# A load of residual rows placed behind a z load, and root chains placed six units later, in a three-layer transformer kernel

**Trace summary.** The page is one execution under the profiler, slowest core; times in us unless marked ns, Lnnn a source line. Parts: engine busy times, 40 slices in busy tenths (PEclk is TensorE's granted clock), DMA queues, the critical chain, the costliest instruction groups (busy, mean ns, idle before and its releaser), DMA issues. The chain is left out here.

```text
span 1359.9 us, 23419 instructions
## 1 busy us (share of the span) xinstructions
PE 1332.6 (98%) x9216; PEld 773.3 (57%) x9216; DVE 1006.8 (74%) x2295; ACT 508.5 (37%) x1260; POOL 383.5 (28%) x304
## 2 busy tenths in 40 slices
PE   8999999999999999999999999999899999999998
PEld 6666666645666666666666666654344434434443
DVE  6444444278988888887888877849998799688684
ACT  4222222243333434333343333320001576666661
POOL 0000000021222222222222222213042396748481
PEclk9999999999999999999999999999999999999999
DMA  9555554541000221102201024336841000000001
GB/s 342 209 205 202 202 186 186 217 178 47 33 32 16 63 63 32 32 17 63 63 32 33 16 63 155 94 84 188 194 162 62 1 1 1 1 1 32 1 32 62
DMA packets 41765, 122.56 MB, mean 90 GB/s; under 512 B 4280, under 2 KB 6968, under 8 KB 34232
## 3 DMA queue, kind: packets, MB, share of 16 engines
q1 hardware_dynamic: 40488, 118.19, 25.8%
q10 hardware_dynamic: 1168, 2.88, 1.1%
HBM read 95.89 MB, written 25.17 MB: 89 GB/s over the span
## 5 line engine op out<-in xcount | busy, mean ns | idle before, releaser
L191 PE MATMUL psum<-xt_hi,hqk_hi 128*128 128x512 f16 x512 | 194.4, 380 | 1.7 <-PEq L215 1.7
L193 PE MATMUL psum<-xt_hi,hqk_lo 128*128 128x512 f16 x512 | 194.0, 379 | 0.0
L192 PE MATMUL psum<-xt_lo,hqk_hi 128*128 128x512 f16 x512 | 194.0, 379 | 0.0
L904 POOL TENSOR_TENSOR hd_rotated<-hd_products 64x512 f32<-64x512 f32 x32 | 40.4, 1262 | 422.3 <-DVE hd_products L1168 422.3
L1565 POOL TENSOR_TENSOR ff_part<-ff_part 128x512 f32<-128x512 f32 x88 | 129.9, 1478 | 83.1 <-DVE ff_part L1697 82.7
L1697 DVE SCALAR_TENSOR_TENSOR ff_part<-psum,gu_scale,ff_part 128x512 f32<-128x512 f32 x176 | 122.8, 742 | 36.7 <-PE psum L1591 31.1
L191 PE MATMUL psum<-hd_wv_hi,xt_hi 128*128 128x256 f16 x512 | 139.5, 273 | 0.0
L193 PE MATMUL psum<-hd_wv_hi,xt_lo 128*128 128x256 f16 x512 | 139.5, 273 | 0.0
L192 PE MATMUL psum<-hd_wv_lo,xt_hi 128*128 128x256 f16 x512 | 139.5, 273 | 0.0
L1590 PE MATMUL psum<-xt_hi,gu 128*128 128x512 f16 x352 | 134.2, 381 | 5.4 <-DVE ff_part L1697 4.8
L1591 PE MATMUL psum<-xt_lo,gu 128*128 128x512 f16 x352 | 134.1, 381 | 0.0
(11 more groups left out here) (196 smaller groups left out, 3072.2 us busy)
## 6 DMA issues: line engine op xcount, KB each, us to landing
xa_kv_t<-in_ctx_t_dram SPq DMA_DIRECT2D x16, 1024.0 KB, 5.5
xa_kv<-in_ctx_dram SPq DMA_DIRECT2D x16, 1024.0 KB, 4.9
w_rows<-in_head_weights_dram SPq DMA_DIRECT2D x10, 1024.0 KB, 8.1
z_scratch<-hd_z_hi SPq DMA_DIRECT2D x32, 256.0 KB, 2.7
z_scratch<-hd_z_lo SPq DMA_DIRECT2D x32, 256.0 KB, 3.4
hqk_lo<-z_scratch SPq DMA_DIRECT2D x8, 1024.0 KB, 8.4
w_rows<-z_scratch SPq DMA_DIRECT2D x8, 1024.0 KB, 8.4
xn<-in_x_dram SPq DMA_DIRECT2D x8, 512.0 KB, 3.8
```

The costliest lines, as they stand in the source:

```text
L191: pe.matmul(out, lh, rh, start=(first and i == 0), stop=False)
L192: pe.matmul(out, lh, rl, start=False, stop=False)
L193: last = pe.matmul(out, ll, rh, start=False, stop=(final and i == k - 1))
```

**Starting point.**

| what | value |
| --- | --- |
| median of three runs | 1357.62 us (1357.37 to 1358.47) |
| profiled execution, its own time | 1361.96 us |
| profiled execution, span | 1359.9 us |
| TensorE (PE) busy | 1332.6 us, 98% of the span |
| VectorE (DVE) busy | 1006.8 us, 74% |
| ScalarE (ACT) busy | 508.5 us, 37% |
| GpSimd (POOL) busy | 383.5 us, 28% |
| one matmul of 128x512, records start every | 0.22 us |
| first part of the root chain in the third tile (VectorE) | 1207.75 to 1210.80 us |
| second part of it | 1216.40 to 1219.46 us |
| row additions on VectorE in the third and fourth tile | 0.73 to 0.75 us each |
| DMA share from 965 to 975 us, data moved | 0.99 to 1.02, 179 to 204 GB/s |

**Task.**

```python
x = x + xattn(layernorm(x), ctx)             # cross attention
# second layer: 16 heads of 128
z = einsum('bnqk,bknd->bqnd', probs, V)
x = x + einsum('bqnd,ndm->bqm', z, W_O) + b_O   # "merge"; x before it is x1, after it x2
# third layer, weights of 4-bit codes with scales per group of 128
gate, up = split(einsum('bsh,oh->bso', layernorm(x), w_gu))
y = einsum('bsi,hi->bsh', silu(gate) * up, w_down)
x = x + y / sqrt(mean(y * y) + 1e-6)
```

**Modification.** In the merge phase the load of x1 of tile 2 is issued behind the second half of tile 2's z; before it was issued behind the first half. In feed-forward the two parts of the root chain go from units 5 and 7 to units 11 and 13, and the four row additions from units 9, 11, 13, 15 to 15, 17, 19, 21. The words given with the change also name x1 being turned in the cross attention; the diff has nothing of that.

```diff
@@ merge_phase, sync queue
                 sp.wait_ge(z_used[1], t)
                 load_z(t, 1)
                 if t == 2:
+                    load_x1(2)
                     load_x1(3)
                     load_down()
                 if t == NT - 2:
                     sp.wait_ge(z_stored, 16 * (HEADS_SMALL + 2 * NT * PAIRS))
                 sp.wait_ge(z_used[0], t)
                 load_z(t + 1, 0)
-                if t == 1:
-                    load_x1(2)
@@ ffn_phase, VectorE, side_work(t, u)
                 if t >= 2:
-                    if u == 5:
+                    if u == 11:
                         root_start(t - 2, 0, TT)
-                    if u == 7:
+                    if u == 13:
                         root_end(0, TT)
-                    if u in (9, 11, 13, 15):
-                        finish(t - 2, (u - 9) // 2)
+                    if u in (15, 17, 19, 21):
+                        finish(t - 2, (u - 15) // 2)
```

**Outcome.** New time over old: 0.9965, so close to no change.

The changed kernel takes 1352.82 us (median of 10, 1351.31 to 1356.29) against 1358.05 us for the kernel before (median of 10 on the same chip): 5.2 us less, ratio 0.9965, 95% interval 0.9955 to 0.9974. The profiled executions have spans of 1354.2 and 1359.9 us, 5.7 us apart. Each lies above its kernel's median: their own times are 1356.29 us, the slowest of the ten, and 1361.96 us.

The account below looks back on a forecast made before the run. The prediction took TensorE to bound the kernel at both places, the third tile's merge and feed-forward's third tile. It summed 1357.6 - 5 - 4 = 1348.6 us, range 1346.3 to 1353.5 us.

Parts of the forecast that it names:

- the load's term: Third tile's merge: issuing x1 behind the second half of z gains 5 us.
- That the root chain meets less work six units on: Feed-forward: there it meets only 0.7 us scalings; VectorE falls back 2 to 2.5 us in all, mostly carried by the banks.
- That feed-forward is worth 4 us: Feed-forward's third tile: 24 matmuls missing in 30 us, about 5.1 us; moving the root chain gains 4 us of it.
- That the load of x1 is worth 5 us: Third tile's merge: x1's megabyte beside z is 5 us of transfer at about 200 GB/s; moved, z lands about when wanted.
- The danger that the prediction named: Merge, feed-forward: x1 pair delays z's second half 5 us or more, root chain stalls TensorE unchanged; about 1360 us; slower 0.04.

**Why the prediction had the direction right and the gain too large.**

The forecast was 1348.6 us, a gain of 9.0 us, of which 5 us from the load and 4 us from feed-forward, with a range of 1346.3 to 1353.5 us. Measured were 1352.82 us against 1358.05 us: faster by 5.2 us, inside the range, near its upper end. Taken alone, the two moves measured 1.3 and 3.5 us by medians. That the total still lies in the range is owed to its upper end, which allowed for a gain of 4.1 us, and not to the load's term, whose cause was wrong.

The main cause of the gain is in feed-forward: 3.5 of the 5.2 us. In its third tile of rows VectorE had the fourth tile's layer norm chain and the first tile's root chain in neighbouring units, fell behind with the additions that free the banks, and TensorE waited 2.2 us at a stretch. With the root chains and row additions moved alone, the kernel took 1354.04 us against 1357.53 us, 3.5 us less; the longest wait fell to 0.4 us, and the third tile, from its own transposes to those of the fourth, took 69.0 instead of 73.4 us. With only the root chain put back into the changed kernel it took 1356.97 us, and the 73.4 us were back.

**That the root chain meets less work six units on: right.** The prediction put VectorE's arrears at its new place at 2 to 2.5 us and counted on the banks to carry most of it. One wait of 0.4 us is left there. Of the two readings of why it helps (away from the layer norm chain, or simply later), a run with the root chain in its old units and 2.3 us of the layer norm chain left out speaks for the first: its trace has 0.7 us of wait and 69.5 us for the third tile (its time, 1354.70 against 1357.34 us with a ratio of 0.9979 to 1.0001, isn't told from no change).

**That feed-forward is worth 4 us: right in mechanism, a little high.** The move alone measured 3.5 us. In profiles it is 4.4 us or 2.7 us, by whether the granted clock dips after the wait: the kernel before took 73.4 us for the tile with a 5 us stretch at clock 0.68; the kernel with only the load of x1 moved took 71.7 us with the same 2.2 us wait at clock 1.00. Full speed here is the level of 2.4 GHz, and the dips are parts of a stretch spent at 1.2 GHz.

**That the load of x1 is worth 5 us: the step that failed.** Moved alone it measured 1.3 us by medians (1356.23 against 1357.53 us, ratio 0.999, interval 0.9978 to 1.0002), which isn't told from nothing. Two things were wrong in it.

The first is the cause. The prediction blamed the megabyte of x1 that shared the DMA engines with z. But ScalarE's queue issues the last group of gate and up codes, 1408 KB, at 955.3 us, 3 us before z. With that load cut to an eighth, z landed in 5.8 us although x1 was still issued beside it, and in 6.0 us with x1 moved away; with the whole load z's two transfers take 14.5 and 22.8 us even with x1 moved. The codes had no row in the prediction at all. Its price of 5 us for a megabyte, at about 200 GB/s, was the rate while the codes were loaded: from 958 to 979 us of the kernel before 3.67 MB moved, at 175 GB/s; with the codes cut, z and x1, 3 MB, had all landed 9.5 us after x1's issue, and for most of that time the engines moved 336 to 484 GB/s. Cutting the codes in the kernel before was worth 2.6 us by medians and 1.9 us by means, so the whole lateness of z costs about that much; moving x1 took back 1.3 us of it by medians, if anything. The Trainium skill, in "DMA: Bandwidth & Descriptors", section "Queues, rings and completion order", says that each DMA engine takes turns between the queues that have work for it, a packet at a time. The trace agrees with it so far as it shows: from 972 to 979.2 us of the changed kernel both queues were moving data, ScalarE's with 18% of the engines' time and the sync queue's with 32%, while TensorE was about to run dry.

The second is the size of the wait. 4.1 us and a dipping clock were read from one execution whose time, 1361.96 us, was above the highest of the 10 runs beside the changed kernel (1360.46 us); only one of 30 later runs of the same kernel was slower (1362.16 us). Three profiles with x1 at the old place show waits for z of 4.1, 1.3 and 2.3 us; three with x1 at the new place show 2.5, 0 and 1.5 us. The means are 2.6 and 1.3 us. Their difference is near the 1.3 us of the medians, but three waits each, spread over 2.5 us and more, don't prove it. The clock dipped in the merge only at 4.1 and 2.5 us.

**The danger that the prediction named did not come.** x1 of the third and fourth tile, issued together, held back nothing: the second half of z was never waited for, GpSimd added the bias to both from 990.3 us on, and VectorE never waited for x1 or the codes of the down weights. The root chain at its new place leaves TensorE a wait of 0.4 us, not the old 2.2 us. The late row additions of the last tile cost nothing either: from its transposes to the end of the span it takes 101.5 us in both kernels (1258.40 to 1359.9 us before, 1252.71 to 1354.2 us after).

What is left open: why the time of z to land differs by 2 to 3 us between executions of the same load order, and how often it does; no run here measured that. Open too is why the codes hold z back so long. By their size it is not explained: 1408 KB at the 400 GB/s or so of the kernel without them would be 3.5 us, an estimate, while z's second transfer landed 24.4 instead of 6.9 us after its issue. Of the clock's dip in feed-forward there is a hint: with the codes cut in the kernel before, nothing waits for z, and ten runs fell into six of 1354.31 to 1354.74 us and four of 1356.34 to 1357.50 us at a lower mean clock, the profiled one with the dip among the four.

**What to carry to other kernels.**

Side work on an engine that frees buffers should be spread by what stands in the neighbouring units: here two dependent chains of 2 to 3 us stalled the bounding engine for 2.5 us side by side and for 0.4 us apart. When a load is late, list what all queues had issued in the microseconds before it, not only the load beside it on its own queue; here the culprit was on another engine's queue. And a DMA wait read from one profile should be priced by several, above all when that profile's own time stands above the median.

**What the runs showed of the hardware that was not expected.**

**Small VectorE steps wait for GpSimd.** A step of the root chain on 128x4 numbers takes 0.16 us or about 1.1 us. VectorE and GpSimd in the changed kernel's timeline:

```profile
1222.47 0.17 DVE L126 TENSOR_SCALAR ff_rms_half<-ff_rms_var 128x4 int32<-128x4 int32 x1
1222.67 1.12 DVE L127 TENSOR_SCALAR ff_rms_y<-ff_rms_half 128x4 int32<-128x4 int32 x1
1223.82 1.07 DVE L129 TENSOR_TENSOR ff_rms_y<-ff_rms_y 128x4 f32<-128x4 f32 x1
1224.93 0.16 DVE L130 SCALAR_TENSOR_TENSOR ff_rms_y<-ff_rms_y,ff_rms_var 128x4 f32<-128x4 f32 x1
```

```profile
1222.50 1.26 POOL L1564 TENSOR_TENSOR ff_part<-ff_part 128x512 f32<-128x512 f32 x1 [0.32 <-DVE ff_part L1696]
1223.73 1.15 POOL L1569 TENSOR_TENSOR hqk_lo<-ff_hidden,hqk_lo 128x512 f16<-128x512 f32 x1
```

The first long step ends at 1223.79 us, where GpSimd's first operation ends (1223.76 us); the second ends at 1224.89 us, where GpSimd's second does (1224.88 us). Nearly two thirds of the chain's 3 us are such waiting: six steps of 0.16 us would be about 1 us. The Trainium skill, in "SBUF — State Buffer", section "SBUF: two separate sides", says that VectorE and GpSimd share a pair of ports under an exclusive lock held for a whole instruction, which a VectorE operation needs if it has two inputs in SBUF or runs in a mode with two ports, and the trace agrees: each long step ends within 0.03 us of GpSimd's. So a chain's length depends on how many GpSimd operations fall beside it: the second part of the layer norm chain, seven steps with one long one among them, took 2.3 us in the kernel before.

**The same wait can cost 2.7 or 4.4 us.** A wait of 2.2 us in feed-forward was followed by a dip of the granted clock in three profiles (0.68, 0.79 and 0.66 in 5 us), in which the third tile took 73.3 to 73.4 us, and by none in the fourth, in which it took 71.7 us; without the wait it takes 69.0 us. In the merge, waits of 4.1 and 2.5 us had a dip and waits of 2.3, 1.5 and 1.3 us had none.
